# One causal-mask product for each diagonal block of transposed scores, in a two-layer attention and feed-forward kernel

## The diff under test

The mask tables grow from the keys of one block to all 128 keys and all blocks of a diagonal tile: 512 columns in layer 1, 256 in layer 2. The identity that brings them in grows to 128 by 128. One mask product covers all partitions of the score bank, also the keys that are later than a whole block; they become zeros after the exponential. Exponentials and products with V then run over all 128 keys in one piece. `seen_columns` falls away.

```diff
-        eye_sb = sb("eye_sb", [P, SLOT], BF16)
-        later_sb = sb("later_sb", [P, P], BF16)
-        later_own_sb = sb("later_own_sb", [P, P], BF16)
+        eye_sb = sb("eye_sb", [P, P], BF16)
+        later_sb = sb("later_sb", [P, 4 * P], BF16)
+        later_own_sb = sb("later_own_sb", [P, 2 * P], BF16)
...
-                for lo, hi, rows in seen_columns(n, i):
-                    ins = nc.scalar.activation(probs[0:rows, s % RING, lo:hi], scores[0:rows, s % SCORE_BANKS, lo:hi], ACT.Exp)
-                ins.then_inc(exp_done, 1)
+                lo, hi = columns_of(n, i)
+                nc.scalar.activation(probs[:, s % RING, lo:hi], scores[:, s % SCORE_BANKS, lo:hi], ACT.Exp).then_inc(exp_done, 1)
...
-                for j, first, end in masked:
-
-                    ins = nc.tensor.matmul(scores[first:end, s % SCORE_BANKS, j * P:(j + 1) * P], eye_sb[:, 0:end - first],
-                                           mask[:], start=False, stop=True)
+                if masked:
+
+                    ins = nc.tensor.matmul(scores[:, s % SCORE_BANKS, lo:lo + mask.shape[-1]], eye_sb[:], mask[:],
+                                           start=False, stop=True)
...
-                for lo, hi, rows in seen_columns(n, i):
-
-                    start = i == 0
-                    stop = hi == BANK and i == key_tiles(n) - 1 or start and keys_of(n, hi // P - 1) <= P
-                    for c in range(GH):
-                        ins = nc.tensor.matmul(ctx_ps[VW * c:VW * (c + 1), lo:hi], V[0:rows, layer, i, GH * hf + c, :],
-                                               probs[0:rows, (s + c) % RING, lo:hi], start=start, stop=stop)
+                lo, hi = columns_of(n, i)
+                for c in range(GH):
+                    ins = nc.tensor.matmul(ctx_ps[VW * c:VW * (c + 1), lo:hi], V[:, layer, i, GH * hf + c, :],
+                                           probs[:, (s + c) % RING, lo:hi], start=(i == 0), stop=(i == key_tiles(n) - 1))
...
-    def later_mask(key, query):
-        return np.broadcast_to(masked(key[:, None, None], query[None, None, :]), (len(key), QPG, len(query))).reshape(len(key), P)
+    def later_mask(key, blocks):
+        return np.concatenate([np.broadcast_to(masked(key[:, None, None], query[None, None, :]),
+                                               (len(key), QPG, len(query))).reshape(len(key), P) for query in blocks], 1)
...
-        "eye": padded(np.eye(SLOT, dtype=np.float32)).astype(bf16),
-        "later": padded(later_mask(keys_seen, query)).astype(bf16),
-        "later_own": padded(later_mask(keys_seen_own, query_own)).astype(bf16),
+        "eye": np.eye(P, dtype=np.float32).astype(bf16),
+        "later": later_mask(token, [token[j * QB:(j + 1) * QB] for j in range(JPT)]).astype(bf16),
+        "later_own": later_mask(token, [query_own, query_own + SHARE * QB]).astype(bf16),
```

More of the change, by code:

```diff
@@ L122, in columns_of @@
     return blocks_of(n, i)[0] * P, BANK
[L125 to L135, removed]
 def natural_units(n, hf, j, pair):
```

## The computation

```python
x = x + attn_a(layernorm(x))     # 32 heads of 16, 8 key heads, causal (block mask is full at 512 tokens)
x = x + ffn(layernorm(x))        # dense 512x512 plus a routed low-rank part
x = x + attn_b(layernorm(x))     # same head counts, other weights, causal
x = x + ffn(layernorm(x))        # same weights as above
# attention: softmax(where(mask, q @ k.T * scale, lowest)) @ v, then an output product
```

## The kernel as it stood

| | |
|---|---|
| median of 3 runs | 254.53 us (254.43 to 265.23) |
| profiled execution | 254.36 us, span 252.0 us on its slowest core |
| TensorE products | 236.7 us busy, 94% of the span |
| TensorE weight loads | 163.1 us, 65% |
| VectorE | 177.1 us, 70% |
| ScalarE | 140.1 us, 56% |
| GpSimd | 74.8 us, 30% |
| chain that ended last | TensorE 77%, VectorE 11%, issue 5% |

### Profiler output for the unedited kernel

The page is one execution under the profiler, slowest core; times in us unless marked ns, Lnnn a source line. Parts: engine busy times, 40 slices in busy tenths (PEclk is TensorE's granted clock), DMA queues, the critical chain, the costliest instruction groups (busy, mean ns, idle before and its releaser), DMA issues.

```text
span 252.0 us, 4870 instructions; the slowest of 8 cores (249.6 to 252.0 us)
## 1 busy us (share of the span) xinstructions
PE 236.7 (94%) x1746; PEld 163.1 (65%) x1746; DVE 177.1 (70%) x470; ACT 140.1 (56%) x413; POOL 74.8 (30%) x88
## 2 busy tenths in 40 slices
PE   7199989999999899999999999999999999999994
PEld 4198766676667457665658469797775654555772
DVE  1987889999887999789235745578869786152551
ACT  2323756758846667748544864344494758574110
POOL 3744827333033600403062512343310033020020
PEclk9999999999999999999999999999999999999999
DMA  5983001300220020010020200000020000000011
GB/s 128 280 200 111 4 1 48 128 1 4 87 65 3 0 68 0 5 62 0 4 83 4 81 24 3 0 21 23 0 87 3 1 4 0 1 3 0 0 43 43
DMA packets 7255, 10.22 MB, mean 41 GB/s; under 512 B 2400, under 2 KB 3760, under 8 KB 7232
## 3 DMA queue, kind: packets, MB, share of 16 engines
q1 hardware_dynamic: 7232, 9.92, 13.4%
HBM read 8.77 MB, written 0.52 MB: 37 GB/s over the span
## 4 chain that ended last, share of the span: by engine, by line
PE 77%; DVE 11%; issue 5%; POOL 3%; DMA 1%; ACT 1%; DVEq 0%; POOLq 0%; ACTq 0%
PE ctx_ps L910 13%; PE scores L888 13%; PE work L857 11%; PE work L787 10%; PE work L804 8%; PE work L810 7%; PE work L806 7%; PE scores L893 4%; DVE xn L1038 4%; DVE rowmax L1111 2%; PE scores L917 2%; DVE roped L1065 2%; PE work L992 1%; DMA x_sb<-in_x 1%; POOL rstd L534 1%
## 5 line engine op out<-in xcount | busy, mean ns | idle before, releaser
L687 ACT ACTIVATE probs<-scores 64x128 f32<-64x128 f32 (+5 forms) x256 | 74.8, 357 | 36.6 <-PE scores L888 18.4
L888 PE MATMUL scores<-QT,KT 128*128 128x512 f32 (+1 forms) x128 | 50.7, 432 | 0.0
L857 PE MATMUL work<-KT,QT 128*128 128x384 f32 (+11 forms) x144 | 42.2, 378 | 0.2
L1107 DVE CUSTOM_DVE_ANT_0 work<-work,seen_sb 128x288 f32<-128x288 f32 (+7 forms) x64 | 34.9, 601 | 2.5 <-PE work L857 2.4
L910 PE MATMUL ctx_ps<-probs,V 64*32 64x128 f32 (+5 forms) x512 | 35.6, 375 | 1.1 <-DVE ctxT L1121 1.1
L857 PEld LDWEIGHTS work<-KT,QT 128*128 128x128 f32 x144 | 23.8, 188 | 12.1 <-issue 6.9
L888 PEld LDWEIGHTS scores<-QT,KT 128*128 128x128 f32 x128 | 23.1, 188 | 10.6 <-ACT probs L687 5.5
L534 POOL TENSOR_TENSOR rstd<-veps,neghalf 128x1 f32<-128x1 f32 x14 | 8.8, 631 | 51.5 <-DVE veps L1028 51.5
L553 POOL TENSOR_TENSOR rot<-qk,sin_sb 128x160 f32<-128x160 f32 (+1 forms) x24 | 15.2, 653 | 22.7 <-DVE qk L1053 14.6
L804 PE MATMUL work<-w_hi,xT_hi 128*128 128x384 f32 (+1 forms) x64 | 20.7, 340 | 0.8 <-ACT xT_hi L623 0.7
L1111 DVE TENSOR_REDUCE rowmax<-work 128x2 f32<-128x128 f32 (+7 forms) x48 | 20.0, 460 | 1.8 <-PE work L866 1.4
(11 more groups left out here) (115 smaller groups left out, 438.6 us busy)
## 6 DMA issues: line engine op xcount, KB each, us to landing
stage<-in_w SPq DMA_DIRECT2D x6, 384.0 KB, 3.4
stage<-in_wd SPq DMA_DIRECT2D x4, 512.0 KB, 3.7
stage<-in_wf SPq DMA_DIRECT2D x2, 536.0 KB, 4.0
x_sb<-in_x SPq DMA_DIRECT2D x4, 256.0 KB, 5.7
probs<-in_w SPq DMA_DIRECT2D x2, 384.0 KB, 8.6
x_own<-x_sb SPq DMA_DIRECT2D x4, 128.0 KB, 2.5
out_x<-x_own SPq DMA_DIRECT2D x2, 256.0 KB, 2.1
b_sb<-in_b SPq DMA_DIRECT2D x1, 384.0 KB, 8.0
```

The source lines that it names most:

```text
L687: ins = nc.scalar.activation(probs[0:rows, s % RING, lo:hi], scores[0:rows, s % SCORE_BANKS, lo:hi], ACT.Exp)
L857: ins = nc.tensor.matmul(bank(unit)[:, 0:len(gs) * keys], QT[:, n % QRING, q, j * P:(j + 1) * P], KT[:, layer, gs[0]:gs[-1] + 1, 0:keys], ...
L888: ins = nc.tensor.matmul(scores[:, s % SCORE_BANKS, lo:hi], KT[:, layer, g, i * P:(i + 1) * P], QT[:, n % QRING, g // 2, lo:hi], start=Tru ...
L1107: drained(nc.vector.tensor_tensor_reduce(bank(unit)[:, 0:keys], bank(unit)[:, 0:keys], seen[:, BANK - keys:BANK], 1.0, MASKED, ALU.add, AL ...
```

## Forecast, written ahead of the run

TensorE was taken to bound the attention: 13.4 us saved there, less 3.2 us in the first two tiles, left 10.2; less a fifth for new waits, about 8 us. Forecast 246.5 us, between 243 and 250.5.

## Measured

The kernel now needs 4.5% less time.

The kernel after takes 0.9546 of the time before, 95% interval 0.9495 to 0.9596: 242.87 and 243.49 us against 254.43 and 254.53 us, some 11.5 us less. The profiled execution took 243.49 us with a span of 241.3 us (254.36 and 252.0 us before).

The account below looks back on a forecast made before the run.

Parts of the forecast that it names:

- 0.19 us of open weight load: Score product behind a layer 1 mask: 0.42 us against 0.23, because 128 mask columns are too short to cover the load.
- the forecast for layer 1: Mask and next score product in layer 1: 0.59 becomes 0.46 us in each of 32 steps, 4.2 us.
- Layer 2: Masks and next scores in layer 2: 0.61 becomes 0.42 us, 32 times, 6.1 us, with 0.07 of the load open.
- The share lost early: First two tiles: half of layer 1's share, 3.2 us, counted as nearly nothing because VectorE is busy 32.51 of 35.00 us.
- The discount for new waits: Waits for VectorE and ScalarE and larger mask loads at the start take a fifth of 10.2 us; about 8 remain.
- whole products with V: Diagonal products with V in one piece: 2.3 us in eight steps of layer 1, 0.8 in eight of layer 2.
- shorter work: ScalarE, in the attention: the change only shortens its work; no gain in us was given for it.
- The way to a slower end: Identity's load open 0.19 us before every mask, gain of products with V lost in waits: about 257 us; slower 0.04.

## Review

### Why the prediction was right in direction and short in size

The forecast was 246.5 us, 243.0 to 250.5, faster by 8 us. Measured was 0.9546 of the time before, about 11.5 us less: 242.87 and 243.49 us, one just below the lower end of that range and one just above it.

**Main cause.** The time fell because the causal masks no longer use narrow products (32 or 64 output partitions) between full-array products. Putting the one full-array mask into the kernel before, and nothing else, gave 0.9685 of the time, some 8 us. Splitting the new mask into two products of 64 output partitions, with nothing else changed, took the kernel after to 257.53 us, above the 254.51 of the kernel before. The products with V in one piece bring most of the rest. The times of those runs hold a stretch of lower granted clock (0.75 over 5 us) that the kernel after did not have. On cores that kept a granted clock of 1.00 and waited for no late transfer, the part from some 55 us to the end took 197.2 us before, 188.8 with the new mask alone, 188.8 to 189.3 with mask and exponentials changed and the products with V still in pieces, and 186.1 after: 8.4 us for the mask, 2.7 for the products with V.

**The place was right, the reason wrong.** The prediction read 0.19 us of open weight load in the score product behind a mask (0.42 us against 0.23), and said that a product of 128 columns is too short to cover it. The amount is right, the reason is not. Two mask products of 512 columns but 64 output partitions still left 0.19 us open, the next load starting only near their end (0.33 us after the masks' own first load); with the mask in two full-array products, the last of 128 columns, 0.06 us was left. Width decides, and length adds at most a little: the mask with a short last piece cost 2.3 us in all. That the forecast for layer 1 came out (0.59 to 0.46 us for mask and next score product) is luck as far as the reason goes, since a mask of 512 columns and full width meets both reasons.

**Layer 2 was sized too small by that reason.** The prediction let 0.07 us of the next keys' load stay open behind a mask of 256 columns. The trace after shows 0.24 us for the score product, practically all covered: 0.61 became 0.36 us and not 0.42, 0.25 instead of 0.19 in 32 steps, 8.0 us of TensorE instead of 6.1.

**The share lost early was sized too large.** The prediction wrote off half of layer 1's share, 3.2 us, because VectorE is nearly full (32.51 of 35.00 us) in a stretch from 25 to 60 us that it took for the first two tiles. VectorE did hold it up to 55 us, where nothing was gained. But only the first tile's masks lie there, and the second tile's start behind 60 us. The mask products of the kernel before (stretch, its us, busy us with their number, clock, DMA share, GB/s):

```profile
0.00:55.00 55.00, 1.91 (x32) 1.00 0.38 103
55.00:60.00 5.00, 0.00 (x0) 1.00 0.01 3
60.00:160.00 100.00, 5.74 (x96) 1.00 0.10 31
160.00:252.00 92.00, 7.88 (x64) 1.00 0.05 16
```

Thirty-two products are eight of layer 1's 32 masked steps, a quarter, and with them goes one of its eight diagonal products with V: 1.3 us by these rows (8 x 0.13 and 0.28), not 3.2.

**The discount for new waits was about right.** The prediction took off a fifth of what was left, 10.2 us. Behind 55 us the rows offer 24 x 0.13 and 7 x 0.28 in layer 1, 5.1 us, and 32 x 0.25 and 8 x 0.14 in layer 2, 9.1 us. The two stretches shortened by 4.1 and 7.0 us, so about a fifth went into new waits, as forecast; VectorE's share of the chain grew from 11% to 15%. The 14.2 us on offer in place of 10.2, from layer 2 and from the second tile, are what made the forecast short.

**The products with V and ScalarE.** Forecast were 3.1 us for whole products with V; the rows give 3.4 (1.28 to 1.00 us in layer 1, 1.14 to 1.00 and 0.71 to 0.57 in layer 2), of which 2.7 reach the end. ScalarE was said only to get shorter work: with the new mask in place, 128 exponentials in place of 256 moved nothing (0.9694 of the time before with them, 0.9685 without).

**The way to a slower end did not come.** The prediction named one: the load of the 128-column identity standing open before each mask, 0.19 us, with the gain of the products with V lost in waits, for a time of about 257 us. A full mask step costs 0.23 us in layer 1 and 0.12 in layer 2, the same as score products of 512 and 256 columns behind a covered load, so the identity's load is hidden.

### What to carry to other kernels

Masks or corrections that touch only part of the output partitions are not cheap because they are small: between full-array products, read in the trace when the next weight load starts, and price a narrow product by its own time plus the load that it leaves open (here 0.19 us). A full-array product with zeros where nothing is to be done can be cheaper even when it streams all columns: here 0.23 us with the next load covered, against 0.17 us and 0.19 us of open load. Before writing off a share because another engine is full in a stretch, count how many of the changed instructions really lie in that stretch.

### What the runs showed that was not expected

Narrow pairs of masks cost a fixed time on top of their columns: two products of 64 output partitions took 0.18 us at 128 columns, 0.23 at 256 and 0.34 at 512. That is 0.11 us for each 256 columns, as if the two halves ran side by side, and, as an estimate from this line, some 0.12 us before the first column. With the 0.19 us left open behind them, a pass through narrow shape costs about 0.3 us here. No run separates what the 0.12 consists of.

The same gap stands behind the products with V, which are narrow too and run for 1 us: in the kernel after, the two products of 288 columns behind one take 0.46 us, while two of 320 columns behind a full mask take 0.29. The first weight load of the 288-column products starts at 58.85 us, 0.99 us after the first product with V. That remains in the kernel and was not tried.
